# Layer 0's latent attention: softmax rows divided on VectorE ahead of the transposes, scores three tiles ahead, projection units one step earlier

## The edit

Once ScalarE has the exponentials and sums of a tile, VectorE takes the reciprocals and multiplies each head's row of exponentials by them in SBUF, one tile ahead of the turns. The spreading matmuls, their half of the output copy and GpSimd's multiply go; the output goes straight from PSUM to its place. The scores are made three tiles ahead and the exponentials two. The projection units lie in steps 1 to 6.

```diff
     H, D, G = 4, LATENT_DIM, 4
     UNITS = [(kind, c) for c in range(NCH) for kind in ("q", "rq", "k", "rk", "w", "v")]
     NU = len(UNITS)
-    UNITS_AT = {s: (2 * s - 4, 2 * s - 3) for s in range(2, NT)}
+    UNITS_AT = {s: (2 * s - 2, 2 * s - 1) for s in range(1, NT - 1)}
     SLOT_AT = [0, 5, 11, 18]
     ROOM = 26
     tag = "_L0"
@@ -733,16 +734,16 @@
             "vv" + tag: ([P, 2, NT, C], F32), "sc" + tag: ([P, H, ROOM * P], F32), "pT" + tag: ([P, NT * H, P], F32),
             "oT" + tag: ([P, G * T], F32), "mask" + tag: ([P, CHUNK], F32), "rope" + tag: ([P, 4, CHUNK], F32),
             "low" + tag: ([P, 4 * H], F32), "low0" + tag: ([P, 4 * H], F32),
-            "rsum" + tag: ([P, 4 * H], F32), "rinv" + tag: ([P, 2 * H], F32), "oR" + tag: ([P, 2, 2 * P], F32),
+            "rsum" + tag: ([P, 4 * H], F32), "rinv" + tag: ([P, 4 * H], F32),
             "table_in" + tag: ([P, 1], F32)})
-        for n in "hT qT kT vv sc pT oT mask rope low low0 rsum rinv oR table_in".split():
+        for n in "hT qT kT vv sc pT oT mask rope low low0 rsum rinv table_in".split():
             t[n] = t[n + tag]
         open_sems(nc, ctx, t, "att0_", LN_SEMS + " unit_done rope_read side_read rope_q rope_k table_here mask_zero mask_here "
-                  "qk_done ev_done exp_done tr_done copied pv_done rinv_done spread_done oR_done o_done "
+                  "qk_done ev_done exp_done tr_done copied pv_done rinv_done norm_done o_done "
                   "out_done biased_done scaled_done x_done")
         SCORES = [t.ps_s[h // 2][:, (h % 2) * CHUNK:(h % 2 + 1) * CHUNK] for h in range(H)]
         RING, VALUES = (t.ps_t[0], t.ps_t[1], t.ps_o[1]), t.ps_o[0]
-        EV0, CP0, PV0, OR0, OT0, SC0 = 4, 2, 1, 1, 2, 1
+        EV0, CP0, PV0, O0, SC0 = 4, 2, 1, 1, 1
         ROPE_UNITS, SIDE_UNITS = 8, 4
 
         def quarter(h):
@@ -825,7 +826,7 @@
                 def turn(n, c, units):
                     i, k = turns[c]
                     if k == 0:
-                        pe.wait_ge(t.exp_done, n * (NT * H) + H * (i + 1))
+                        pe.wait_ge(t.norm_done, n * (NT * H) + H * (i + 1))
                     await_bank(pe, n, "turn", c, units)
                     for h in range(H):
                         mm = nc.tensor.transpose(bank_of("turn", c)[:, h * P:(h + 1) * P], row(i, h, k * P, (k + 1) * P),
@@ -836,7 +837,7 @@
                     pe.wait_ge(t.copied, n * NTC + (turns_of[i][-1] + 1 + CP0))
                     if i in (0, 4):
                         await_unit_read(pe, n, UNITS.index(("v", i // 4)))
-                    pe.wait_ge(t.oR_done, n * NT + (i + OR0))
+                    pe.wait_ge(t.o_done, n * NT + (i + O0))
                     if ahead is not None:
                         pe.wait_ge(t.hT_ready, ahead)
                     for k in range(i + 1):
@@ -844,17 +845,11 @@
                             mm = nc.tensor.matmul(VALUES[quarter(h), 0:P], t.vv[:, side, k, quarter(h)],
                                                   t.pT[:, k * H + h, :], start=(k == 0), stop=(k == i))
                     mm.then_inc(t.pv_done, 1)
-                    pe.wait_ge(t.rinv_done, n * NT + (i + 1))
-                    for h in range(H):
-                        r = (i % 2) * H + h
-                        mm = nc.tensor.matmul(VALUES[quarter(h), P:2 * P], t.rinv[:, r:r + 1].to_broadcast([P, D]),
-                                              t.ident[:, :], start=True, stop=True)
-                    mm.then_inc(t.spread_done, 1)
 
                 def norm_ahead(n, b, c):
                     if c:
                         pe.wait_ge(t.hT_ready, b * NCH + c)
-                    pe.wait_ge(t.oR_done, n * NT + (c + OR0))
+                    pe.wait_ge(t.o_done, n * NT + (c + O0))
                     pe.wait_ge(t.ln_xn, b * NT + 4 * (c + 1))
                     for j in range(4):
                         mm = nc.tensor.transpose(VALUES[:, j * P:(j + 1) * P], t.xn[:, 4 * c + j, :], t.ident[:, :])
@@ -869,8 +864,8 @@
                         unit(0, 0, u, SCORES[u % 4])
                     for u in range(NU - 4, NU):
                         await_unit_read(pe, 0, u)
-                    scores(0, chunks_of[0][0], 0)
-                    scores(0, chunks_of[1][0], 0)
+                    for i in range(3):
+                        scores(0, chunks_of[i][0], 0)
 
                 def group(n, g, side, first, last, next_b):
                     more = not last or next_b is not None
@@ -878,9 +873,9 @@
                         early, u0, late, u1 = split(s)
                         if not more:
                             u0 = u1 = ()
-                        m, i = at(n, s + 2)
-                        qk = chunks_of[i] if s + 2 < NT or more else []
-                        qk_side = side if s + 2 < NT else 1 - side
+                        m, i = at(n, s + 3)
+                        qk = chunks_of[i] if s + 3 < NT or more else []
+                        qk_side = side if s + 3 < NT else 1 - side
                         for c in qk[0:1]:
                             scores(m, c, qk_side)
                         normed = last and next_b is not None
@@ -907,8 +902,7 @@
                     n = b * G + (G - 1)
                     values(n, NT - 1, 1)
                     await_loads(pe, t, "w_out0")
-                    pe.wait_ge(t.o_done, n * NT + (NT + OT0))
-                    pe.wait_ge(t.oR_done, n * NT + (NT + OR0))
+                    pe.wait_ge(t.o_done, n * NT + (NT + O0))
                     if next_b is not None:
                         await_unit_read(pe, n + 1, NU - 1)
                     else:
@@ -943,13 +937,16 @@
 
                 def row_scale(n, i):
                     dve.wait_ge(t.exp_done, n * (NT * H) + H * (i + 1))
-                    nc.vector.reciprocal(t.rinv[:, (i % 2) * H:(i % 2 + 1) * H], t.rsum[:, (i % 4) * H:(i % 4 + 1) * H])\
-                        .then_inc(t.rinv_done, 1)
-
-                def take_output(n, i):
-                    dve.wait_ge(t.spread_done, n * NT + (i + 1))
-                    dve.wait_ge(t.o_done, n * NT + (i - 1 + OT0))
-                    nc.vector.tensor_copy(t.oR[:, i % 2, :], VALUES[:, 0:2 * P]).then_inc(t.oR_done, 1)
+                    at0 = (i % 4) * H
+                    nc.vector.reciprocal(t.rinv[:, at0:at0 + H], t.rsum[:, at0:at0 + H]).then_inc(t.rinv_done, 1)
+                    dve.wait_ge(t.rinv_done, n * NT + (i + 1))
+                    for h in range(H):
+                        whole = row(i, h, 0, (i + 1) * P)
+                        nc.vector.tensor_scalar(whole, whole, t.rinv[:, at0 + h:at0 + h + 1], None, ALU.mult).then_inc(t.norm_done, 1)
+
+                def take_output(n, g, i):
+                    dve.wait_ge(t.pv_done, n * NT + (i + 1 + PV0))
+                    nc.vector.tensor_copy(t.oT[:, ds(g * T + i * P, P)], VALUES[:, 0:P]).then_inc(t.o_done, 1)
 
                 def unit(n, g, u, ps):
                     kind, c = UNITS[u]
@@ -987,30 +984,31 @@
                     dve.wait_ge(t.x_loaded, 16)
                     dve.sem_inc(t.ev_done, EV0)
                     dve.sem_inc(t.pv_done, PV0)
-                    dve.sem_inc(t.oR_done, OR0)
-                    dve.sem_inc(t.o_done, OT0)
+                    dve.sem_inc(t.o_done, O0)
                     dve.sem_inc(t.scaled_done, SC0)
                     ln_vector_normalise(nc, dve, t, 0)
                     ln_vector_modulate(nc, dve, t, 0, 0, CA, SA, [t.hT[:, c * CHUNK:(c + 1) * CHUNK] for c in range(NCH)])
                     for u in range(NU):
                         unit(0, 0, u, SCORES[u % 4])
                     dve.wait_ge(t.mask_here, 1)
-                    for i in range(2):
+                    for i in range(3):
                         evacuate(0, chunks_of[i][0])
+                    row_scale(0, 0)
 
                 def group(n, g, side, first, last, next_b):
                     more = not last or next_b is not None
                     for s in range(NT):
-                        m, i = at(n, s + 2)
-                        qk = chunks_of[i] if s + 2 < NT or more else []
+                        m, i = at(n, s + 3)
+                        qk = chunks_of[i] if s + 3 < NT or more else []
                         units = UNITS_AT.get(s, ()) if more else ()
-                        done = (n, s - 1) if s >= 1 else (n - 1, NT - 1)
-                        if s >= 1 or not first:
-                            row_scale(*done)
                         for c in qk[0:1]:
                             evacuate(m, c)
-                        if s >= 1 or not first:
-                            take_output(*done)
+                        if s + 1 < NT or more:
+                            row_scale(*at(n, s + 1))
+                        if s >= 1:
+                            take_output(n, g, s - 1)
+                        elif not first:
+                            take_output(n - 1, g - 1, NT - 1)
```

(24 more changed lines are left out.)

## What the kernel has to compute

```python
N_HEAD = 16; LATENT = 32                 # B = 4, T = 1024, C = 128, hd = 8
qkv = x @ c_attn_w.T + c_attn_b          # x is the modulated layer norm of the input
q, k, v = heads(q), heads(k), heads(v)
q_lat = q @ q2l_w.T + q2l_b              # 8 -> 32 for each head
k_lat = k @ kv2l_w.T + kv2l_b
v_lat = v @ kv2l_w.T + kv2l_b
q_lat = q_lat * cos + _rotate_half(q_lat) * sin
k_lat = k_lat * cos + _rotate_half(k_lat) * sin
q_for_k = q_lat @ wqk_w.T + wqk_b
att = jnp.einsum('bhql,bhkl->bhqk', q_for_k, k_lat) * L ** (-0.5)
att = jnp.where(causal, att, -jnp.inf)
att = jax.nn.softmax(att, axis=-1)
y_lat = jnp.einsum('bhqk,bhkl->bhql', att, v_lat)
y = (y_lat @ l2o_w.T + l2o_b).transpose(...).reshape(B, T, C)
return y @ cproj_w.T + cproj_b
```

## Baseline

| | before |
|---|---|
| time, median of 3 runs | 4688.21 us (4686.8 to 4688.65) |
| the profiled execution | 4683.7 us, span 4681.9 us |
| TensorE busy | 4154.4 us (89%) |
| VectorE busy | 2718.5 us (58%) |
| ScalarE busy | 2642.3 us (56%) |
| GpSimd busy | 284.5 us (6%) |

### Profiler output for the unedited kernel

The page is one execution under the profiler, slowest core; times in us unless marked ns, Lnnn a source line. Parts: engine busy times, 40 slices in busy tenths (PEclk is TensorE's granted clock), DMA queues, the critical chain, the costliest instruction groups (busy, mean ns, idle before and its releaser), DMA issues. The chain is left out here.

```text
span 4681.9 us, 94470 instructions
## 1 busy us (share of the span) xinstructions
PE 4154.4 (89%) x31130; PEld 2711.8 (58%) x31130; DVE 2718.5 (58%) x9169; ACT 2642.3 (56%) x5899; POOL 284.5 (6%) x328
## 2 busy tenths in 40 slices
PE   6989899988964799997999999999659999999997
PEld 4555555555733566674565565655445565655655
DVE  5656566654445311115767767676677766677666
ACT  2767677772340233334757656576337756567664
POOL 1111111110040000000000000000120000000000
PEclk7999999998986799998999999999879999999998
DMA  2000000001000000000000000000000000000000
GB/s 70 2 2 2 2 2 2 2 2 46 1 0 0 1 0 0 0 0 23 6 7 6 7 7 6 6 6 6 1 6 6 6 7 8 7 6 6 6 7 19
DMA packets 22140, 35.10 MB, mean 7 GB/s; under 512 B 4313, under 2 KB 18530, under 8 KB 21218
## 3 DMA queue, kind: packets, MB, share of 16 engines
q1 hardware_dynamic: 21730, 29.94, 2.0%
HBM read 27.84 MB, written 2.10 MB: 6 GB/s over the span
## 5 line engine op out<-in xcount | busy, mean ns | idle before, releaser
L583 ACT COPY pT_L<-ps_t 128x512 f32<-128x512 f32 (+1 forms) x1280 | 646.1, 548 | 757.3 <-PE ps_t L379 757.1
L575 ACT ACTIVATE sc_L<-sc_L,low_L 128x128 f32<-128x128 f32 (+7 forms) x1024 | 798.9, 783 | 4.6 <-DVE low_L L482 4.6
L379 PE MATMUL ps_t<-ident,sc_L 128*128 128x128 f32 x4608 | 662.3, 280 | 32.2 <-DVE sc_L L492 22.1
L379 PEld LDWEIGHTS ps_t<-ident,sc_L 128*128 128x128 f32 x4608 | 510.3, 141 | 247.8 <-issue 193.2
L368 PE MATMUL ps_s<-kT_L,qT_L 64*128 64x512 f32 (+3 forms) x3072 | 640.6, 522 | 2.3 <-issue 1.7
L395 PE MATMUL ps_o<-pT_L,vv_L 128*64 128x256 f32 (+1 forms) x5120 | 609.2, 368 | 27.1 <-DVE oT_L L496 25.8
L395 PEld LDWEIGHTS ps_o<-pT_L,vv_L 128*64 128x64 f32 x5120 | 329.8, 136 | 354.8 <-issue 134.9
L492 DVE TENSOR_SCALAR sc_L<-sc_L,rinv_L 128x128 f32<-128x128 f32 (+7 forms) x1024 | 486.0, 517 | 18.3
L476 DVE TENSOR_SCALAR_CACHE_REDUCE sc_L<-ps_s 128x512 f32<-128x512 f32 x512 | 333.2, 688 | 177.3 <-PE ps_s L368 177.1
L1171 PEld LDWEIGHTS ps_o<-f_w,hid_F 128*128 128x128 f32 x3328 | 393.2, 192 | 64.6 <-issue 59.3
L368 PEld LDWEIGHTS ps_s<-kT_L,qT_L 64*128 64x128 f32 x3072 | 255.5, 187 | 286.1 <-issue 223.7
(11 more groups left out here) (330 smaller groups left out, 5280.4 us busy)
## 6 DMA issues: line engine op xcount, KB each, us to landing
wbuf_L<-in_wqkv SPq DMA_DIRECT2D x64, 192.0 KB, 2.3
f_w<-in_f_w SPq DMA_DIRECT2D x2, 2304.0 KB, 10.8
f_w<-in_f_w SPq DMA_DIRECT2D x2, 1024.0 KB, 7.0
out_x<-x SPq DMA_DIRECT2D x4, 512.0 KB, 3.2
wmod<-in_wmod SPq DMA_DIRECT2D x1, 1536.0 KB, 6.6
w_out<-in_w_out SPq DMA_DIRECT2D x2, 512.0 KB, 4.3
cos<-in_cos SPq DMA_DIRECT2D x1, 512.0 KB, 5.2
sin<-in_sin SPq DMA_DIRECT2D x1, 512.0 KB, 6.2
```

Source lines behind the costliest of these rows:

```text
L379: mm = nc.tensor.transpose(TURNED[c % 2][:, (q * H + h) * P:(q * H + h + 1) * P], t.sc[:, i % SLOTS, h, (k + q) * P:(k + q + 1) * P], t.id ...
L575: nc.scalar.activation(t.sc[:, i % SLOTS, h, 0:w], t.sc[:, i % SLOTS, h, 0:w], ACT.Exp, bias=t.low[:, r:r + 1], scale=-1.0, accum_out=t.rs ...
L583: nc.scalar.copy(t.pT[:, i // 2 % 2, k * H:(k + m) * H, (i % 2) * P:(i % 2 + 1) * P], TURNED[c % 2][:, 0:m * H * P].rearrange("p (j c) -> ...
```

## A guess before measuring

TensorE bounds on the whole, but alternates with VectorE over single score banks: 34 plus 26.5 us, near 60 per group against 56.4, some 55 us more, less a few at batch ends; forecast 4738 us, 4665 to 4800 in 8 of 10.

## Measured

Slower: a run takes 2.4% more time than it did.

| | before | after |
|---|---|---|
| time, median | 4688.43 us (4686.8 to 4691.42) | 4798.76 us (4794.34 to 4806.35) |
| ratio | | 1.0238, 95% interval 1.0225 to 1.0251 |
| the profiled execution's span | 4681.9 us | 4800.7 us |

The change makes the kernel 110 us slower. The page of the changed kernel: its span, its busy times, and among the costliest groups the scores and the new divisions.

The account below looks back on a forecast made before the run.

Parts of the forecast that it names:

- The four two-chunk steps: Latent attention, steps with two chunks of scores: VectorE carries 7.0, 7.9, 7.1 and 9.4 us plus latencies, 34 in all.
- The other four steps: Latent attention, the remaining four steps of a group: they stay TensorE's or ScalarE's, about 26.5 us.
- Near 60 us for each group against 56.4, 16 x 3.5 us: Latent attention of layer 0, 16 groups of eight query tiles: each grows from 56.4 to near 60 us, some 55 us more.
- A few microseconds given back at the end of each batch: End of each batch: a few microseconds come back, as no GpSimd step follows the output copy.
- Earlier projection units load VectorE's full steps further: Latent attention: moving the projection units earlier puts two more rope evacuations into VectorE's full steps; no separate size given.
- TensorE sheds 49.5 us of spreading: Latent attention: the change takes the spreading matmuls from TensorE, 49.5 us of busy time.
- The way to the other side: Latent attention: divisions fill only VectorE's waits for scores, TensorE keeps its pace without spreading, near 4640 us; chance of faster 0.27.

## Looking back

### Why the prediction had the direction right and the size wrong

The measured outcome is 110 us slower, 4798.8 us against 4688.4. The forecast was 50 us slower, 4738 us, with 4800 as the upper bound.

**The main cause.** The four score banks are single. TensorE can't make the next chunk until VectorE has taken the last one, and VectorE can't take what isn't made, so in the steps with two chunks the two engines alternate. The change puts 231.5 us of divisions into VectorE's list between these evacuations, and its lead of three tiles moves every evacuation one step forward, to a step with one turn less for TensorE. Both were measured alone. With the divisions cut to one column of each row, the changed kernel took 4719.9 us, 79 less. A load nearly as wide (213.8 us) on VectorE alone, added to the kernel before, cost 78 us although VectorE then still idled 72 of 300 us. The lead alone, added to the kernel before, cost 75 us although it adds no work to any engine. TensorE's idle time ahead of the scores went from 45.3 to 111.9 us with the whole change.

**The four two-chunk steps: 34 us, set by VectorE.** Right. They took 33.1 us in a group at full clock and 34.06 in one that lost some, with VectorE busy for 30.0 and TensorE for 25.1 at full clock (forecast about 25). Step by step the forecast was less close: 7.4, 8.2, 8.3 and 9.2 us against 7.6, 8.5, 7.7 and 10.0 with the latencies, so that errors of up to 0.8 us cancel in the sum, which is in part luck. With the divisions cut to one column these steps took 29.5 us: the width of the divisions costs 3.6 us of a group, and all of it here.

**The other four steps: 26.5 us, set mostly by TensorE.** Right in kind, 1.2 us short: they took 27.7 us with TensorE busy 25.1. They took 27.7 with the divisions cut to one column too, and 26.2 in the kernel before, so it is the order and not the divisions that lengthens them.

**Near 60 us for each group against 56.4, 16 x 3.5 us.** This term was too small, and it is the larger of the two that failed: a group inside a batch grew by 6.0 us, from a mean of 56.5 to 62.5. Over the 15 measured periods that is 38 us more than 3.5 each. Its own parts, 34 and 26.5, sum to 60.5 and not 60, and a plain group at full clock took 60.8. The rest came from two things left out. One group of each batch but the last also holds the next batch's layer norm on VectorE; such groups took 57.4 us before and 65.0 now, where the others average 61.6, because this work now lengthens steps that VectorE already fills. And the lower clock lengthens many groups: the same kind of group took 60.8 us at a granted clock of 1.00 and 61.8 at 0.97.

**A few microseconds given back at the end of each batch.** Wrong, and the other step that failed. A period across a batch's end went from 72.6 to 85.4 us. It holds a whole group too, and beyond that it grew by 6.7 us, 20 us over the three ends. The next batch's normalised input is turned there in steps 0 and 1, into the bank of the outputs, and so waits for VectorE's copy of the last output. On VectorE's list that copy stands behind the four evacuations of tile 4's first chunk (four of about 0.61 us) and, now, four divisions (1.41 us). TensorE's timeline in the changed kernel:

```profile
291.73 0.81 PE L855 MATMUL ps_o<-ident,xn_L 128*128 128x128 f32 x4 [1.89 <-DVE oT_L L949]
299.25 1.11 PE L855 MATMUL ps_o<-ident,xn_L 128*128 128x128 f32 x4 [3.34 <-DVE oT_L L949]
301.34 2.07 PE L806 MATMUL ps_o<-hT_L,w_lat 128*128 128x512 f32 x2 [0.98 <-DVE hT_L L967]
```

The second one waits 3.34 us, against 2.10 for the same wait in the kernel before:

```profile
273.02 0.65 PE L860 MATMUL ps_o<-ident,xn_L 128*128 128x128 f32 x4 [2.10 <-DVE oR_L L952]
```

The first projection unit, which the change brought into step 1, waits again behind it and then runs at the lower clock, 2.07 us against 1.02 to 1.13 elsewhere, and tile 4's second chunk of scores stands behind both. The units are the larger part of it: with them back in steps 2 to 7, 4.0 of the 6.7 us went away, and with the divisions cut to one column 1.6. The prediction priced the GpSimd step that falls away and did not walk through this stretch.

**The clock was left out.** The prediction took every duration of TensorE from a kernel whose granted clock (the share of full speed that TensorE was given) was 1.00 in the stretches read. Over windows of 300 us it fell to 0.94 and 0.93 in the changed kernel, from 0.97 and 0.99. In one group TensorE waited 2.11 us for VectorE and then ran at the lower level:

```profile
452.49 2.09 PE L822 MATMUL ps_s<-kT_L,qT_L 32*128 32x512 f32 x8 [2.11 <-DVE low_L L934]
454.50 1.51 PE L845 MATMUL ps_o<-pT_L,vv_L 128*32 128x128 f32 x24
```

The same scores take 1.14 us at full clock and the values 0.86. For the lead alone a share was measured: ten unused matmuls in its longest wait brought the lost clock (the time x (1 - granted clock), summed over the layer) from 43 us back to 12 and the time from 4761.8 to 4746.1 us. In the changed kernel unused matmuls at the end of four steps, or of two, cost 7 us (within the noise) and 15. They did hold the clock at 1.00 in a group inside a batch, which then took 61.9 us: no less than the 61.8 without them at a clock of 0.97, and 1.1 more than 60.8 without them at 1.00. So inside the batches the clock costs the changed kernel about 1 us of a group that loses some. For the whole layer I estimate its share at no more than 43 us, the lost clock of 55 us less the 12 of before; at the ends of the batches it wasn't separated. It is not needed for a loss: with the load on VectorE alone a group kept a clock of 1.00 and took 59.4 us against 56.4. The Trainium skill, in "TensorE: Matmul & The Clock Gate", section "A second HAM failure mode: psum-queue depth-cycling", tells of a kernel whose short idle times between groups of matmuls make the clock swing; the traces here agree, with 12 us of lost clock before and 43 with the lead alone.

**Earlier projection units load VectorE's full steps further.** Not in the changed kernel's groups: with the units back in steps 2 to 7 a group inside a batch took 62.9 us and not 62.5, an end 3.6 us less, and the whole 4797.5 us, the same. Alone, on the kernel before, the move cost 27 us, half of it across the ends of batches (72.6 to 77.2 us, three times).

**TensorE sheds 49.5 us of spreading.** It did, but what of that reached the end was outweighed. The three costs measured alone, 75, 78 and 27 us, sum to 180, and less all of the spreading to 130, still over 110. How the difference divides between the shed spreading and costs that overlap wasn't separated; nor was the division with a lead of two tiles tried.

**The way to the other side**, in which VectorE's divisions fill only its idle time and the kernel ends near 4640 us, did not come about. With the lead of three tiles the width of the divisions still cost 79 us, and with the lead of two a load whose result nobody reads cost 78. The steps with many turns have idle time on VectorE, but each tile's division has its place in VectorE's list, and in the full steps the scores wait behind it.

### What to carry to other kernels

An engine at 60% busy is not free where it hands single buffers to and fro with the bounding engine: sum the work of both step by step, take the longer of each, and walk through the boundary stretches as well as the steady group. A deeper lead is not harmless by itself. It changes which work stands beside which. Here it moved the heaviest evacuations beside the lightest steps of TensorE: in a group at full clock the four steps that alternate gained 1.6 us and the four that TensorE bounds lost 3.4. With a lower clock in most groups on top, it cost 75 us with no instruction added. The Trainium skill's "Perfetto Trace Analysis", section "Matmuls", advises that independent groups of matmuls rotate through different banks so that evacuation overlaps the next group; no run here shows it for the scores, as all four score banks are taken by the four heads at once.

### What the runs showed of the hardware

Waits of TensorE of 1.6 to 2.1 us were in some groups followed by several microseconds at the lower clock: scores of 1.14 us took 2.09, values of 0.86 took 1.51. The wait alone does not decide it. In the changed kernel a wait of 2.11 us at the same place came in 14 groups; in nine of them the scores right behind it still took 1.14 us, and in five 1.35 to 2.09. With the lead alone, ten unused matmuls in such a wait paid for themselves, 16 us of its 75; in the changed kernel unused matmuls saved nothing.

The division of a 128x1 column costs VectorE 205 ns in the trace, and four of them in a row 0.58 us; at 128x1024 four take 2.74 us. The added time for width is thus about 2.2 us for four full rows.
